# Row maxima split into three bfloat16 parts, weights' loads first in the queue's step, GpSimd's inverse root one step later

## What was changed

The negated maximum is split into three bfloat16 parts whose sum is exact: VectorE writes the upper half of the word, subtracts, writes the upper half of the rest, subtracts again. The three parts stand in different columns of the tile that TensorE turns, now as bfloat16, and picks has a one for each of them, with its sign, so that the same 16 matmuls add the parts up, in bfloat16. On SyncE the weights' loads come ahead of those of x and the context within a step. GpSimd computes the first inverse root, and the remaining masks, a step later.

```diff
-INV_ROOT = 1
+INV_ROOT = 2
...
+DIAGONALS = 20
...
-MASKS = 2
+MASKS = 3
...
-        pick = sb("pick", [P, GROUPS], F32)
-        picks = sb("picks", [P, GROUPS, P], F32)
+        places = sb("places", [P, DIAGONALS], F32)
+        pick = sb("pick", [P, 2, GROUPS], F32)
+        picks = sb("picks", [P, GROUPS, P], BF16)
...
-        nT = sb("nT", [P, P], F32)
+        nT = sb("nT", [P, P], BF16)
...
-            steps([(0, load_next_x), (LOAD_CTX, load_next_ctx), (W_LOAD, load_weights)],
+            steps([(W_LOAD, load_weights), (0, load_next_x), (LOAD_CTX, load_next_ctx)],
...
-                nc.tensor.transpose(turn[:, 0:P], nmax[:, n % 2, :, :].rearrange("p r c -> p (r c)"),
-                                    ident[:, :]).then_inc(n_turned, 1)
+                upper = nmax[:, n % 2, :, :].rearrange("p r c -> p (r c)").bitcast(BF16)
+                nc.tensor.transpose(turn[:, 0:P // 2].bitcast(BF16),
+                                    upper.rearrange("p (c t) -> p c t", t=2)[:, :, 1],
+                                    identb[:, :]).then_inc(n_turned, 1)
...
-            act.wait_ge(pick_ready, 1)
-            nc.scalar.activation(picks[:, :, :], pick[:, :].unsqueeze(2).to_broadcast([P, GROUPS, P]),
+            act.wait_ge(pick_ready, 3)
+            nc.scalar.activation(picks[:, :, :], pick[:, 1, :].unsqueeze(2).to_broadcast([P, GROUPS, P]),
...
-                nc.scalar.activation(nT[:, :], turn[:, 0:P], ACT.Copy).then_inc(n_copied, 1)
+                nc.scalar.activation(nT[:, :], turn[:, 0:P // 2].bitcast(BF16), ACT.Copy).then_inc(n_copied, 1)
...
-            nc.vector.tensor_reduce(pick[:, :],
-                                    ident[:, :].rearrange("p (r c) -> p c r", c=HD)[:, 0:GROUPS, :],
+            nc.vector.tensor_reduce(places[:, :],
+                                    ident[:, :].rearrange("p (r c) -> p c r", c=HD)[:, 0:DIAGONALS, :],
                                     AX, ALU.add).then_inc(pick_ready, 1)
+            dve.wait_ge(pick_ready, 1)
+            diagonal = places[:, :].rearrange("p (s g) -> p s g", g=GROUPS)
+            nc.vector.tensor_tensor(pick[:, 0, :], diagonal[:, 4, :], diagonal[:, 1, :], ALU.subtract
+                                    ).then_inc(pick_ready, 1)
+            dve.wait_ge(pick_ready, 2)
+            nc.vector.tensor_tensor(pick[:, 1, :], pick[:, 0, :], diagonal[:, 3, :], ALU.subtract
+                                    ).then_inc(pick_ready, 1)
...
                 nc.vector.tensor_reduce(nmax[:, u, :, 0:GROUPS], tops[:, :, :, :], AX, ALU.min
+                                        ).then_inc(split_steps, 1)
+                nc.vector.tensor_reduce(upper_half(u, 1), tops[:, :, :, :], AX, ALU.min, negate=True
+                                        ).then_inc(split_steps, 1)
+
+            def upper_half(u, s):
+
+                half = nmax[:, u, :, s * GROUPS:(s + 1) * GROUPS].bitcast(BF16)
+                return half.rearrange("p r (g t) -> p r g t", t=2)[:, :, :, 1]
+
+            def pairs(u, s):
+
+                both = nmax[:, u, :, s * GROUPS:(s + 2) * GROUPS]
+                return both.rearrange("p r (t g) -> p r g t", t=2)
+
+            def split_maxima(n):
+                u = n % 2
+                dve.wait_ge(split_steps, n * 4 + 2)
+                nc.vector.tensor_reduce(nmax[:, u, :, 2 * GROUPS:3 * GROUPS], pairs(u, 0), AX, ALU.add
+                                        ).then_inc(split_steps, 1)
+                dve.wait_ge(split_steps, n * 4 + 3)
+                rest = nmax[:, u, :, 2 * GROUPS:3 * GROUPS].unsqueeze(3)
+                nc.vector.tensor_reduce(upper_half(u, 3), rest, AX, ALU.min, negate=True
+                                        ).then_inc(split_steps, 1)
+                dve.wait_ge(split_steps, n * 4 + 4)
+                nc.vector.tensor_reduce(nmax[:, u, :, 4 * GROUPS:5 * GROUPS], pairs(u, 2), AX, ALU.add
                                         ).then_inc(nmax_ready, 1)
...
-                   (SCORE, limit_maxima), (W_MAXIMA, weight_maxima), (W_FACTORS, weight_factors),
+                   (SCORE, limit_maxima), (SCORE, split_maxima), (W_MAXIMA, weight_maxima), (W_FACTORS, weight_factors),
```

More of the change, by code:

```diff
@@ L300, in layers @@
         nmax_ready = sem("nmax_ready")
+        split_steps = sem("split_steps")
         st_done = sem("st_done")
```

## What the kernel has to compute

```python
def _mha(q, k, v):                      # q = layernorm(x), k = v = ctx, HEADS = 16, hd = 32
    scores = jnp.einsum('bhqd,bhkd->bhqk', qh, kh) / math.sqrt(hd)
    scores = jnp.where(causal[None, None], scores, -10000.0)
    attn = jax.nn.softmax(scores, axis=-1)
    out = jnp.einsum('bhqk,bhkd->bhqd', attn, vh)
...
x = x + _mha(_layernorm(x), ctx, ctx)
hid = _layernorm(x)
gate = _mx_linear(hid, w_gate)          # _mx_linear rounds both operands in blocks of 32
up = _mx_linear(hid, w_up)
x = x + _mx_linear(jax.nn.silu(gate) * up, w_down)
```

## Baseline

| | |
|---|---|
| median of 3 runs | 714.97 us (712.72 to 718.73) |
| profiled execution | 715.2 us, span 713.4 us |
| busy in the span | TensorE 691.3, VectorE 610.1, ScalarE 531.5, GpSimd 436.9 us |
| granted TensorE clock | 0.995 of full speed |
| turning the row maxima (L503) and subtracting them (L517) | 1 and 16 float32 matmuls a tile |
| HBM | 29.43 MB read, 8.39 MB written |

### Profiler output for the unedited kernel

The page is one execution under the profiler, slowest core; times in us unless marked ns, Lnnn a source line. Parts: engine busy times, 40 slices in busy tenths (PEclk is TensorE's granted clock), DMA queues, the critical chain, the costliest instruction groups (busy, mean ns, idle before and its releaser), DMA issues.

```text
span 713.4 us, 23043 instructions
## 1 busy us (share of the span) xinstructions
PE 691.3 (97%) x8824; PEld 472.3 (66%) x8869; DVE 610.1 (86%) x1428; ACT 531.5 (75%) x919; POOL 436.9 (61%) x451
## 2 busy tenths in 40 slices
PE   8999999999999999999999999999999999999997
PEld 4788888888888888898554555555545545544443
DVE  5588989998899999988689989889888798888886
ACT  4545577767677776777598888888888788777776
POOL 5677888888798888878545445444354344344342
PEclk9999999999999999999999999999999999999999
DMA  6332133323123322220000000000000000000001
GB/s 196 106 104 74 68 105 105 95 89 106 62 76 106 107 91 76 76 62 3 1 2 31 31 29 17 31 16 31 16 31 15 30 31 16 31 15 32 28 18 46
DMA packets 20990, 39.31 MB, mean 55 GB/s; under 512 B 2320, under 2 KB 2448, under 8 KB 20880
## 3 DMA queue, kind: packets, MB, share of 16 engines
q1 hardware_dynamic: 20880, 37.82, 15.7%
HBM read 29.43 MB, written 8.39 MB: 53 GB/s over the span
## 4 chain that ended last, share of the span: by engine, by line
PE 60%; POOL 19%; DVE 10%; issue 8%; ACT 2%; DMA 0%; POOLq 0%; SPq 0%; DVEq 0%; ACTq 0%
PE s_ps L574 30%; PE o_ps L600 15%; POOL wy L851 5%; POOL wy L840 5%; DVE tops L910 5%; PE turn L586 4%; PE o_ps L532 4%; POOL x L822 2%; POOL hT L859 2%; POOL wM L859 2%; DVE hT L1034 2%; PE s_ps L443 1%; PE s_ps L517 1%; POOL rstd L817 1%; PE s_ps L483 1%
## 5 line engine op out<-in xcount | busy, mean ns | idle before, releaser
L866 POOL TENSOR_TENSOR qT<-pT,ctx 128x512 fp8e4<-128x512 f32 x128 | 152.3, 1190 | 200.2 <-DVE ctx L1107 200.2
L732 ACT ACTIVATE qT<-qT 128x512 bf16<-128x512 fp8e4 x128 | 146.1, 1141 | 14.6 <-DVE kT L1100 13.6
L574 PE MATMUL s_ps<-gateT,hT 128*128 128x512 bf16 x494 | 129.3, 381 | 1.6 <-issue 0.5
L574 PE MATMUL s_ps<-upT,hT 128*128 128x512 bf16 x499 | 130.1, 380 | 0.7
L600 PE MATMUL o_ps<-downT,kT 128*128 128x512 bf16 x500 | 129.3, 379 | 0.9 <-issue 0.2
L532 PE MATMUL o_ps<-vals,pT 128*128 128x33 f32 x1024 | 124.5, 277 | 4.3 <-issue 4.2
L532 PEld LDWEIGHTS o_ps<-vals,pT 128*128 128x128 f32 x1024 | 119.5, 192 | 11.0 <-issue 7.2
L1072 DVE TENSOR_TENSOR pT<-pT,s_ps 128x512 f32<-128x512 f32 x128 | 87.7, 685 | 43.5 <-ACT pT L719 38.8
L739 ACT ACTIVATE kT<-turn 128x512 bf16<-128x512 bf16 x128 | 76.2, 596 | 44.5 <-PE turn L586 44.2
L1078 DVE TENSOR_REDUCE ctx<-pT 128x16 f32<-128x512 f32 x128 | 87.8, 686 | 4.4
L574 PEld LDWEIGHTS s_ps<-upT,hT 128*128 128x128 bf16 x512 | 50.3, 98 | 61.1 <-issue 1.1
(11 more groups left out here) (104 smaller groups left out, 1230.0 us busy)
## 6 DMA issues: line engine op xcount, KB each, us to landing
x<-x_dram SPq DMA_DIRECT2D x32, 256.0 KB, 2.6
ctx<-ctx_dram SPq DMA_DIRECT2D x32, 256.0 KB, 2.9
out_dram<-pT SPq DMA_DIRECT2D x32, 256.0 KB, 2.0
wraw<-w_gate_dram SPq DMA_DIRECT2D x16, 256.0 KB, 3.6
wraw<-w_up_dram SPq DMA_DIRECT2D x16, 256.0 KB, 3.9
wraw<-w_down_dram SPq DMA_DIRECT2D x16, 256.0 KB, 4.2
ident<-identity_dram SPq DMA_DIRECT2D x1, 64.0 KB, 1.8
```

The costliest lines, as they stand in the source:

```text
L574: mm = nc.tensor.matmul(to[:, s, :], hT[:, tile, k * P:(k + 1) * P], w[:, k, cols], start=(k == 0), stop=(k == NK - 1))
L732: nc.scalar.activation(blocks_last(fzb[:, s, :]), fz8[:, c % 3, :].rearrange("p (b j) -> p j b", b=NB), ACT.Copy).then_inc(fzb_ready, 1)
L866: nc.gpsimd.tensor_tensor(fz8[:, c % 3, :].rearrange("p (b j) -> p b j", b=NB), inter[:, s, :].rearrange("p (b j) -> p b j", b=NB), finv[: ...
```

## Expected

The prediction took VectorE's queue to set the pace in the attention stage. It summed +8 us over about 25 tiles and -4 us in the first tiles to about +4 us: 719 us, 8 times in 10 between 707 and 729 us.

## On the chip

The kernel now needs 2.1% more time.

The changed kernel takes 730.28 us, median of 4 executions (727.08 to 731.03), against 714.08 us of the kernel before: ratio 1.0214, 95% interval 1.0182 to 1.0247. It is slower by about 15 us, and lies outside the forecast range.

A forecast was written before the change was run, and what follows sets the result against it.

The forecast's parts named there:

- VectorE's queue, not TensorE, sets the pace, so cut TensorE work is worth little in the middle tiles: Attention stage, 140 to 220 us: the maxima's reductions lost only 1.1 us to TensorE in 240 us, so VectorE's queue sets the pace.
- Each tile's four operations add at most 0.8 us to VectorE: VectorE in each tile: the split adds four small operations, a dependent one starting 0.20 us after the one before.
- With the weights' loads first and some idle time taken up, 0.3 us a tile is left, 8 us in all: About 25 tiles: loads first free 0.26 us each, leaving 0.54; an earlier subtraction gives back 0.2, so +0.3 us each, +8.
- The first tiles, where TensorE is fullest, gain 0.77 us each, 4 us in all: 20 to 60 us, VectorE busy 29.36 of 40 us, TensorE 37.89: some 5 tiles gain 0.77 us from the shorter subtraction, -4.
- The move of GpSimd's inverse root costs nothing: GpSimd's small chain moves from a full step to an emptier one; nothing is counted for it.
- The strongest way to a loss was that no idle time takes up the four operations, ending near 729 us: Loss case: no idle time takes up VectorE's four operations, 0.54 us over 27 tiles, and no gain at the start.

## Looking back

### Why the prediction was wrong

The main cause of the loss is TensorE's clock. The change took 0.77 us a tile off TensorE's subtraction, and TensorE then ran in spells at 1.2 GHz instead of 2.4: the granted clock of the span fell from 0.995 to 0.953. With 12 float32 matmuls of zeros a tile put back on TensorE, adding nothing to the scores, the changed kernel went from 730.28 to 721.46 us, by ratios 9.2 of the 15.3 us lost (roughly 6 to 12, an estimate from the two intervals), and its clock came back to 0.997 in the profiled execution; among its four executions the time rose as the clock fell, from 718.30 us at 0.997 to 730.79 at 0.974. No other single part is as large: the four new VectorE operations, added with float32 subtraction, cost 5.7 us; the weights' loads ahead alone gained 3.4 us; the later inverse root alone cost 2.2 us by the ratios, within its uncertainty. These four sum to 13.7 us of 15.3; the rest is inside the intervals.

Point by point:

- *VectorE's queue, not TensorE, sets the pace, so cut TensorE work is worth little in the middle tiles.* Right as long as the clock is full. With the bfloat16 turn and subtraction alone in the kernel before, at a clock of 1.00, a pair of middle tiles (14 to 16) took 20.28 us, against 20.31 before. From 260 to 320 us in the changed kernel, again at 1.00, VectorE is busy 57.37 of 60 us, TensorE only 53.35.
- *Each tile's four operations add at most 0.8 us to VectorE.* Right, 0.75 us. *With the weights' loads first and some idle time taken up, 0.3 us a tile is left, 8 us in all.* The mechanism was right and the size too large: the four operations and the loads first together cost 5.7 - 3.4 = 2.3 us. In the steady tiles of the kernel with both, a pair of tiles takes 20.59 us against 20.28 with the loads first only, 0.31 us for 1.5 us of added operations. Idle time gave some of the difference, as forecast: a wait of 0.45 us for ScalarE's factors in that pair is gone. But 0.73 us came from a side that the forecast had not seen: VectorE's making of the rounding constants, 1.29 us beside a GpSimd operation, took 0.56 us once the four operations had pushed it past that one. Two of VectorE's other long operations in that pair became 0.26 and 0.22 us longer, and one 0.18 us shorter.
- *The first tiles, where TensorE is fullest, gain 0.77 us each, 4 us in all.* This step failed. Between tiles 1 and 5 the changed kernel took 41.87 us where the one before took 39.01, with the clock down to 0.87 in 20 to 60 us. The price was right for a full clock only: in the changed kernel with the old order of loads the clock held until 47 us, and from tile 0 to 3 it took 26.49 us against 28.84, 0.78 us less a tile; then its clock fell too, and by tile 5 the gain was gone (63.16 us, against 62.08 before).
- *The granted clock isn't mentioned in the forecast; its prices come from rows near full clock.* This is the missing term of the sum, put at nothing without a reason, and the one that carried most of the measured outcome: 9 us on a forecast of 719.
- *The move of GpSimd's inverse root costs nothing.* Not refuted in the time: 712.37 us with it, 710.82 without, overlapping intervals. It isn't free in the trace: with the move, VectorE's small operation behind the second inverse root took 1.22 us instead of 0.16 in 3 of 14 cases, beside a GpSimd addition, and after a wait of 1.16 us there tile 29 started 1.65 us later.
- *The strongest way to a loss was that no idle time takes up the four operations, ending near 729 us.* The time came out close to there, but not by that way: with the four operations and the loads first, and TensorE's work as before, the kernel took 716.18 us. That the figure nearly met is chance.

The kernel before had given a sign of the missing term: its clock of 0.98 from 140 to 220 us was one spell near 186 to 190 us, with TensorE's records full (columns: length; busy us of TensorE's matmuls and weight loads, VectorE, ScalarE, GpSimd; clock, DMA share, GB/s):

```profile
186.00:190.00 4.00, 4.00 (x65) 3.62 (x68) 3.80 (x5) 1.65 (x2) 3.39 (x4) 0.62 0.02 4
```

That a wait for a load set off the spells was a fair reading of the trace: before the longest spell, from 107 to 128 us, TensorE waited 0.73 us for the context. But with the old order of loads in the changed kernel it took 733.36 us, with a clock of 0.944 to 0.953, and its two longest spells came before the only such wait (0.28 us). TensorE also waited 0.90 us for VectorE there, which GpSimd's second inverse root had held up by 1.15 us; in the kernel before VectorE waited for that root at the same tile too (0.99 us), and no spell followed. What sets off a spell isn't shown.

The cost doesn't scale with the clock alone. With the bfloat16 turn and subtraction alone in the kernel before, ten executions at a clock of 0.952 to 0.981 took 712.30 to 723.86 us; its ratio of 1.0033 is far from the changed kernel's. The largest loss in one stretch was where TensorE stayed full at the lower level for several tiles, as in the changed kernel from tile 9 to 13: 50.07 us, against 41.13 before. That the loss by the clock is larger with the four operations (9.2 us) than without (2.4 us net, 0.0 to 4.7) is seen and not explained.

The Trainium skill, "TensorE: Matmul & The Clock Gate", in its part 1 on the clock gate, says that the clock has only two levels and that TensorE's recent activity chooses between them. The rows agree: windows of 1 us inside a spell show 0.50, others 1.00, and only windows with a switch in them lie between. Its section "HAM oscillation — how this bites in real kernels" explains falls by waits for loads between short groups of matmuls. The spell at 107 us would fit, but the runs differ: with the old order of loads the spells came without such a wait.

### What to carry to other kernels

Where TensorE is nearly full and not the engine that sets the pace, work taken off it may not be free time but a lower clock: look at the granted clock by stage of the first profile after such a change, before looking for a new wait. Test it by giving the work back as matmuls that add zeros; if the granted clock rises and the kernel gets faster, it was the clock. A bundle of three changes hid one that gained, the loads' order (710.82 us against 713.88): time the parts alone.

### What was not expected of the hardware

The clock fell where TensorE's records are as dense as in kernels that kept it. In the changed kernel they fill 7.63 of the 8 us ahead of the fall near 29 us:

```profile
21.00:29.00 8.00, 7.63 (x169) 7.00 (x163) 5.40 (x11) 3.81 (x6) 3.28 (x4) 1.00 0.61 174
28.00:29.00 1.00, 1.00 (x11) 1.00 (x10) 0.00 (x0) 1.00 (x2) 1.00 (x1) 1.00 0.47 82
29.00:30.00 1.00, 1.00 (x24) 0.85 (x27) 0.72 (x2) 0.93 (x2) 1.00 (x2) 0.55 0.98 344
30.00:31.00 1.00, 1.00 (x24) 1.00 (x24) 0.23 (x1) 0.00 (x0) 0.75 (x4) 0.50 0.26 98
31.00:32.00 1.00, 1.00 (x18) 0.78 (x13) 0.18 (x1) 0.00 (x0) 0.86 (x3) 0.50 0.00 0
32.00:33.00 1.00, 1.00 (x9) 1.00 (x7) 1.00 (x2) 0.23 (x1) 1.00 (x1) 0.74 0.00 0
```

With 12 float32 matmuls of zeros a tile added to the changed kernel, the same 8 us are less full, and the clock held at 1.00 until 112 us:

```profile
21.00:29.00 8.00, 7.33 (x193) 6.70 (x194) 5.40 (x11) 3.06 (x7) 2.54 (x4) 1.00 0.50 160
```

In the changed kernel itself it held from 260 to 320 us, with 53.35 of 60 us busy. So in these kernels the busy share of the records, whose ends are modelled, didn't tell whether the clock would hold. Float32 matmuls with one operand of zeros held it up: 0.997 over the span of the profiled execution with them, 0.953 without. Further back the records do differ (from 17 to 21 us 2.84 us of 4 in the changed kernel, 3.42 in the kernel before), and what set off the fall stays open.

The four operations got about half of their time back from one neighbour. The timeline of the kernel before with the loads first alone shows VectorE's making of the rounding constants (L1044) beside GpSimd's rounding of the hidden layer (L829):

```profile
185.99 1.06 DVE L1034 TENSOR_SCALAR hT<-wy 128x1536 uint16<-128x1536 uint16 x1
...
186.18 1.77 POOL L829 TENSOR_TENSOR z<-h,inv 128x512 fp8e4<-128x512 f32 x1
...
187.08 1.29 DVE L1044 TENSOR_SCALAR wM<-hT 128x1536 bf16<-128x1536 bf16 x1
```

With the four operations added to that kernel, VectorE's came after GpSimd's had ended (the timeline of that kernel, L1070 and L830):

```profile
188.25 1.05 POOL L830 TENSOR_TENSOR z<-h,inv 128x512 fp8e4<-128x512 f32 x1
...
190.15 0.56 DVE L1070 TENSOR_SCALAR wM<-hT 128x1536 bf16<-128x1536 bf16 x1
```

Each ran about 0.7 us shorter apart, and VectorE got 0.73 us of a pair's 1.5 back there. With the later inverse root alone (and the loads first) the constants took 0.56 us too, and a pair was only 0.17 us shorter, so this isn't worth its full length. The Trainium skill, "SBUF — State Buffer", section "SBUF: two separate sides", says that VectorE in some modes and GpSimd take a shared pair of ports in turn, one blocking the other. The first rows agree: GpSimd's operation started beside a VectorE operation that ran until 187.05 us, VectorE's next one started beside GpSimd's, which ran until 187.95, and each is about 0.7 us longer, where the wait for the one before it would be 0.87 us.
